# Expert pairs run one further, marks of the routing table batched in bfloat16, first gathers from the table itself

**Profiler page.** How to read it: one execution, slowest core, us unless ns; L and a number is a source line. 1 busy time by engine, 2 the same in 40 slices (tenths; PEclk the granted TensorE clock), 3 DMA queues, 4 the chain that set the end, 5 groups by cost and what they waited for, 6 DMA issues and landing times. The chain is left out here.

```text
span 1751.7 us, 30383 instructions
## 1 busy us (share of the span) xinstructions
PE 1536.8 (88%) x8720; PEld 1118.1 (64%) x8721; DVE 1158.8 (66%) x2321; ACT 896.1 (51%) x2052; POOL 914.6 (52%) x1101
## 2 busy tenths in 40 slices
PE   4799999999999999999946888999998838999984
PEld 4688888888888888888723555666655636444431
DVE  5788877778877789777726889888986673000000
ACT  4766677666777666777715433544334350322221
POOL 0244444444344444444445877787877216566653
PEclk9899999999999999999977999999999855999997
DMA  5222222222212222222234211222233184344442
GB/s 181 85 99 99 93 74 83 108 98 99 92 57 96 99 100 91 86 79 85 99 118 153 61 46 45 69 77 65 88 100 109 55 254 176 72 75 77 77 76 44
DMA packets 104506, 164.01 MB, mean 94 GB/s; under 512 B 30209, under 2 KB 56833, under 8 KB 104129
## 3 DMA queue, kind: packets, MB, share of 16 engines
q1 hardware_dynamic: 86224, 126.39, 22.1%
q0 software_dynamic: 9376, 19.55, 6.2%
q10 hardware_dynamic: 8784, 16.78, 2.6%
HBM read 125.91 MB, written 35.74 MB: 92 GB/s over the span
## 5 line engine op out<-in xcount | busy, mean ns | idle before, releaser
L1414 PE MATMUL conv_whole<-kv,toep 128*128 128x512 f32 x640 | 351.5, 631 | 24.1 <-DVE prods L1300 24.1
L819 PE MATMUL ring<-xn_hi,win_hi 128*128 128x256 f32 x1088 | 322.8, 297 | 14.7 <-ACT zs L454 9.6
L819 PE MATMUL ring<-xn_lo,win_hi 128*128 128x256 f32 x1088 | 308.5, 284 | 0.0
L819 PE MATMUL ring<-xn_hi,win_lo 128*128 128x256 f32 x1088 | 307.9, 283 | 0.0
L377 POOL TENSOR_TENSOR yz<-ysum,zs 128x256 f32<-128x256 f32 x128 | 103.2, 806 | 312.3 <-DVE ysum L712 312.3
L618 DVE SCALAR_TENSOR_TENSOR xc<-xraw,convw,xc 128x256 f32<-128x256 f32 x384 | 232.4, 670 | 0.0
L819 PEld LDWEIGHTS ring<-xn_hi,win_hi 128*128 128x128 f32 x1088 | 207.3, 191 | 37.0 <-issue 16.0
L1416 PEld LDWEIGHTS conv_half<-kv,toep 128*128 128x128 f32 x640 | 124.2, 194 | 158.4 <-issue 158.4
L819 PEld LDWEIGHTS ring<-xn_lo,win_hi 128*128 128x128 f32 x1088 | 208.5, 192 | 0.7
L819 PEld LDWEIGHTS ring<-xn_hi,win_lo 128*128 128x128 f32 x1088 | 207.6, 191 | 0.0
L487 ACT ACTIVATE mix<-mix,cum_neg 128x256 f32<-128x256 f32 (+1 forms) x512 | 183.8, 441 | 3.3 <-POOL mix L398 2.9
(11 more groups left out here) (254 smaller groups left out, 3339.9 us busy)
## 6 DMA issues: line engine op xcount, KB each, us to landing
mix<-sums SPq DMA_DIRECT2D x64, 768.0 KB, 5.8
xt<-in_x SPq DMA_DIRECT2D x16, 512.0 KB, 3.6
xr<-in_x SPq DMA_DIRECT2D x16, 512.0 KB, 3.7
x<-xr SPq DMA_DIRECT2D x16, 512.0 KB, 2.8
ke<-in_ctx SPq DMA_DIRECT2D x32, 256.0 KB, 4.0
toep<-padded SPq DMA_DIRECT2D x32, 256.0 KB, 3.8
xn<-xn_b ACTq DMA_DIRECT2D x32, 256.0 KB, 2.0
out<-x SPq DMA_DIRECT2D x32, 256.0 KB, 3.6
```

What stands on the lines that cost most here:

```text
L819: mm = nc.tensor.matmul(out, l[a], r[b], start=i == 0, stop=i == len(pairs) - 1)
L1414: nc.tensor.matmul(yw[lb][:], toep[:, u, (lb - mb) * P:(lb - mb + 1) * P], kv[:, u, mb, 0:WB], start=mb == 0, stop=mb == lb)
```

**Starting point.**

| what | value |
|---|---|
| median of the timed runs | 1757.89 us |
| the profiled execution's own time, its span | 1753.42 us, 1751.7 us |
| TensorE, VectorE, ScalarE, GpSimd busy | 88%, 66%, 51%, 52% |
| routing begins on VectorE, the table is read | 1409.05 us, 1469.85 us |
| first rows turned for the experts | 1477.05 us |
| additions begin, last but one pair to last pair in the loop | 1693.79, 1700.67, 1707.48 us |
| last product of TensorE, last addition issued | 1734.71 for 3.78 us, 1740.80 for 1.58 us |
| granted clock of TensorE, mean | 0.942 |

**Reference program.**

```python
logits = jnp.einsum('bsh,eh->bse', x, classifier_w)            # 12 = 8 routed + 4 that pass x on
probs = jax.nn.softmax(logits, axis=-1)
_, idx = jax.lax.top_k(probs + e_score_correction_bias, 2)
rw = jnp.take_along_axis(probs, idx, axis=-1) * 1.5
w_full = jnp.sum(jax.nn.one_hot(idx, 12) * rw[..., None], axis=-2)
act = jax.nn.silu(einsum('bsh,eih->bsei', x, gate_w)) * einsum('bsh,eih->bsei', x, up_w)
expert_out = jnp.einsum('bsei,ehi->bseh', act, down_w)
out = einsum('bse,bseh->bsh', w_full[..., :8], expert_out) + x * sum(w_full[..., 8:])
x = x + out                                                    # x here is the layernormed x
```

**Change tried.** The marks are made in batches of eight groups by instructions on bfloat16, all on VectorE, two batches deep; the token number is split into its group (0 to 31) and its row (1 to 128), with a product for each half in one matmul of 144 columns, and the halves are joined afterwards. The experts' numbers of the tiles are computed on GpSimd, the identity matrix is built in `route`. In `experts` the first two gathers and weighings take their indices straight from the table, each engine's loop runs for one pair of tiles more, and the code behind the loops is gone. The cut diff:

```diff
-        DEEP = 4
+        AT_ONCE, DEEP = 8, 2
...
+        is_place = sb("is_place", [P, DEEP, AT_ONCE, P], BF16)
+        is_tile = sb("is_tile", [P, DEEP, AT_ONCE, TILES], BF16)
+        worth = sb("worth", [P, DEEP, AT_ONCE, 2, TILES], BF16)
...
 @block.gpsimd (route)
+            nc.gpsimd.memset(rt["ident"][:], 0.0).then_inc(const_set, 1)
+            nc.gpsimd.affine_select(out=rt["ident"][:], ...)
-            for q in range(TOPK * NG):
-                if not on_gpsimd(q):
-                    continue
-                wait_for(pool, table_mm, q - DEEP + 1)
-                nc.gpsimd.tensor_scalar(is_place[:, q % DEEP, :], number[:], place_p[:, q:q + 1], None, ALU.is_equal)...
-                nc.gpsimd.tensor_scalar(is_tile[:, q % DEEP, :], number[:, 0:TILES], place_t[:, q:q + 1], ...)
+            pool.wait_ge(ends_ready, 1)
+            nc.gpsimd.tensor_scalar(total, tileno, ends[0:1, 0:1], None, ALU.is_ge).then_inc(tile_step, 1)
+            for e in range(1, NR - 1):
+                nc.gpsimd.tensor_scalar(one, tileno, ends[0:1, e:e + 1], None, ALU.is_ge).then_inc(tile_step, 1)
+                pool.wait_ge(tile_step, 2 * e)
+                nc.gpsimd.tensor_tensor(total, total, one, ALU.add).then_inc(tile_step, 1)
+                pool.wait_ge(tile_step, 2 * e + 1)
 @block.tensor (route)
             for q in range(TOPK * NG):
-                nc.tensor.matmul(table[:, 0:TILES], is_place[:, q % DEEP, :], is_tile[:, q % DEEP, :], start=q == 0,
+                g, u, i = q // AT_ONCE, q // AT_ONCE % DEEP, q % AT_ONCE
+                if i == 0:
+                    pe.wait_ge(marked_at, MARKS * (g + 1))
+                nc.tensor.matmul(table[:, 0:2 * TILES], is_place[:, u, i, :], worth[:, u, i, :, :].rearrange("p w t -> p (w t)"),
 @block.vector (route)
+            then(nc.vector.tensor_copy(number_b[:], number[:]))
+            then(nc.vector.tensor_copy(height_b[:], height[:].rearrange("p k h -> p (k h)")))
...
-            then(nc.vector.tensor_scalar(tilee[:], tileno, ends[0:1, 0:1], None, ALU.is_ge))
-            for e in range(1, NR - 1):
-                then(nc.vector.scalar_tensor_tensor(tilee[:], tileno, ends[0:1, e:e + 1], tilee[:], ALU.is_ge, ALU.add))
...
-            for q in range(TOPK * NG):   (the marks of VectorE, two tensor_scalar each)
+            then(nc.vector.tensor_copy(place_b[:], place_p[:]))
+            then(nc.vector.tensor_copy(tile_b[:], place_t[:]))
+            def against(numbers, keys, g, n):
+                a, b = numbers[:, 0:n], keys[:, g * AT_ONCE:(g + 1) * AT_ONCE]
+                return over(a, 0, [list(a.ap[0]), [0, AT_ONCE], [1, n]]), over(b, 0, [list(b.ap[0]), [1, AT_ONCE], [0, n]])
+            for g in range(BATCHES):
+                u = g % DEEP
+                wait_for(dve, table_mm, AT_ONCE * (g - DEEP + 1))
+                nc.vector.tensor_tensor(is_tile[:, u, :, :], *against(number_b[:], tile_b[:], g, TILES), ALU.is_equal)...
+                nc.vector.tensor_tensor(is_place[:, u, :, :], *against(number_b[:], place_b[:], g, P), ALU.is_equal)...
+                dve.wait_ge(marked_at, MARKS * g + 1)
+                _, high = against(number_b[:], height_b[:], g, TILES)
+                nc.vector.tensor_tensor(worth[:, u, :, 0, :], is_tile[:, u, :, :], high, ALU.mult)...
+                nc.vector.tensor_scalar(worth[:, u, :, 1, :], is_tile[:, u, :, :], within[:, 0:1], None, ALU.mult)...
...
+            then(nc.vector.tensor_copy(low_part[:], table[:, TILES:2 * TILES]))
+            then(nc.vector.scalar_tensor_tensor(found[:], table[:, 0:TILES], float(P), low_part[:], ALU.mult, ALU.add))
 @block.gpsimd (experts)
-            nc.gpsimd.memset(ident[:], 0.0).then_inc(const_set, 1)
-            pool.wait_ge(const_set, 1)
-            nc.gpsimd.affine_select(out=ident[:], ...)
+            def gather_first(t):
+                nc.gpsimd.indirect_dma_start(out=xg[:, t, :], ..., ap=rt["tokens"][:, t:t + 1]...)
-            for it in range(2):
-                for u in range(2):
-                    gather(2 * it + u, u, it)
-                    if it:
-                        weigh(u, u, 0)
+            for t in range(2):
+                gather_first(t)
+            for t in range(2):
+                weigh_first(t)
+                gather(2 + t, t, 1)
...
-            with nc.gpsimd.Fori(3, TILES // 2 + 1) as it:
-                with nc.gpsimd.If(it < more + 2):
+            with nc.gpsimd.Fori(3, TILES // 2 + 2) as it:
+                with nc.gpsimd.If(it < more + 3):
...
-            for u in range(2):
-                add(2 * more + u, u)
 @block.scalar (experts)
-            with nc.scalar.Fori(2, TILES // 2) as it:
-                with nc.scalar.If(it < more + 1):
+            with nc.scalar.Fori(2, TILES // 2 + 1) as it:
+                with nc.scalar.If(it < more + 2):
...
-            nc.scalar.copy(actt[:, 1, :, :]..., pa[1][:, 0:KF * P]).then_inc(a_taken, 1)
-            output(2 * more + 1, 1, more)
 @block.vector (experts)
-            each_used_pair(nc.vector, more_pairs(nc.vector), TILES // 2, body)
+            each_used_pair(nc.vector, more_pairs(nc.vector) + 1, TILES // 2 + 1, body)
 @block.tensor (experts)
-            each_used_pair(nc.tensor, more, TILES // 2, body)
-            turn_act(2 * more + 1, 1)
-            down(2 * more + 1, 1)
+            each_used_pair(nc.tensor, more + 1, TILES // 2 + 1, body)
```

More of the change, by code:

```diff
@@ L1487, in route @@
         ends = sb("ends", [P, NR])
+        starts = sb("starts", [P, NR])
         zeros = sb("zeros_r", [P, DM])
@@ L1491, in route @@
         place_t = sb("place_t", [P, TOPK * NG])
-        token = sb("token_r", [P, TOPK, NG])
+        height = sb("height_r", [P, TOPK, NG])
+        within = sb("within_r", [P, 1])
         number = sb("number_r", [P, P])
-        is_place = sb("is_place", [P, DEEP, P])
-        is_tile = sb("is_tile", [P, DEEP, TILES])
-        tilee = sb("tilee", [1, TILES])
+        number_b = sb("number_b", [P, P], BF16)
+        height_b = sb("height_b", [P, TOPK * NG], BF16)
+        place_b = sb("place_b", [P, TOPK * NG], BF16)
+        tile_b = sb("tile_b", [P, TOPK * NG], BF16)
+        is_place = sb("is_place", [P, DEEP, AT_ONCE, P], BF16)
+        is_tile = sb("is_tile", [P, DEEP, AT_ONCE, TILES], BF16)
+        worth = sb("worth", [P, DEEP, AT_ONCE, 2, TILES], BF16)
+        low_part = sb("low_part", [P, TILES])
+        found = sb("found", [P, TILES])
+        tilee = sb("tilee", [1, 2, TILES + 2])
         pp = ctx.enter_context(nc.psum_tensor("prefix", [P, 512], F32))
@@ L1506, in route @@
         step = sem("r_step")
-        marked_place, marked_pool, table_mm = sem("marked_place"), sem("marked_pool"), sem("table_mm")
+        marked_at, table_mm = sem("marked_at"), sem("table_mm")
+        ends_ready, tile_step = sem("ends_ready"), sem("tile_step")
         cleared = sem("cleared_r")
         weighed, w_stored = sem("weighed"), sem("w_stored")
-        ZERO_SHARE, PLACED = 24, 69
-        def on_gpsimd(q):
-            return q % 3 == 2
+        ZERO_SHARE = 26
+        BATCHES = TOPK * NG // AT_ONCE
+        MARKS = 4
+        TILE_STEPS = 1 + 2 * (NR - 2)
         block = ctx.enter_context(nc.Block())
@@ L1549, in _ @@
                            allow_small_or_imprecise_dtypes=True).then_inc(const_set, 1)
-            nc.gpsimd.iota(token[:], [[0, TOPK], [P, NG]], base=1, channel_multiplier=1,
+            nc.gpsimd.iota(height[:], [[0, TOPK], [1, NG]], base=0, channel_multiplier=0,
+                           allow_small_or_imprecise_dtypes=True).then_inc(const_set, 1)
+            nc.gpsimd.iota(within[:], [[0, 1]], base=1, channel_multiplier=1,
                            allow_small_or_imprecise_dtypes=True).then_inc(const_set, 1)
@@ L1553, in _ @@
                            allow_small_or_imprecise_dtypes=True).then_inc(const_set, 1)
-            pool.wait_ge(const_set, 7)
+            nc.gpsimd.memset(rt["ident"][:], 0.0).then_inc(const_set, 1)
+            pool.wait_ge(const_set, 9)
+            nc.gpsimd.affine_select(out=rt["ident"][:], in_=rt["ident"][:], compare_op=ALU.not_equal, fill=1.0, base=0,
+                                    pattern=[[-1, P]], channel_multiplier=1).then_inc(const_set, 1)
             nc.gpsimd.affine_select(out=before[:], in_=before[:], compare_op=ALU.is_gt, fill=0.0, base=0,
                                     pattern=[[1, P]], channel_multiplier=-1).then_inc(const_set, 1)
-            flat_token = token[:].rearrange("p k h -> p (k h)")
-            hold(pool, step, PLACED, pool_held)
-            for q in range(TOPK * NG):
-                if not on_gpsimd(q):
-                    continue
-                wait_for(pool, table_mm, q - DEEP + 1)
-                nc.gpsimd.tensor_scalar(is_place[:, q % DEEP, :], number[:], place_p[:, q:q + 1], None, ALU.is_equal).then_inc(marked_pool, 1)
-                nc.gpsimd.tensor_scalar(is_tile[:, q % DEEP, :], number[:, 0:TILES], place_t[:, q:q + 1], flat_token[:, q:q + 1],
```

(88 more changed lines are left out.)

**Predicted.** VectorE was taken to bound routing and GpSimd to pace the experts. Routing -7.3, first gathers -2.2 and ending +1.7 sum to -7.8 us; 7.4 was taken off 1757.9, predicting 1750.5 us, range 1745 to 1756.

**Effect.** The edit saved 0.61% of the run time.

The changed kernel takes 1746.06 us (median of 7 runs, 1743.49 to 1752.96) against 1757.64 us of the kernel before (7 runs, 1755.24 to 1762.48): a ratio of 0.9939, with a 95% interval of 0.9919 to 0.9958, so 10.7 us less by the ratio (the two medians alone lie 11.6 us apart). The forecast was 1750.5 us, 7.4 us less.

A forecast was written before the change was run, and what follows sets the result against it.

The forecast's parts named there:

- VectorE bounds routing: Routing, last place sum to finished table: VectorE is the limit, needing 32.0 us for 64 single marks shared by GpSimd and TensorE.
- The cost of the new batches: Routing's marks on VectorE: 3.1 us a batch, 24 us for eight with overlap, plus 2.3 us for TensorE's last eight products.
- the saving on the marks: Routing, last place sum to table: eight batches on VectorE instead of 64 single marks save 5.7 us.
- The expert numbers off VectorE: Routing: six steps of 281 ns, their start, cast and pair count leave VectorE, saving 2.9 us; conversions and joining add 1.3.
- The first gathers: Start of experts: each loses an index copy with its wait; the second gather starts 2.2 us sooner relative to the table.
- GpSimd paced the experts as said: Experts' loop after the second gather: GpSimd sets the pace at 13.7 us a pair, unchanged.
- The end was forecast 1.7 us longer: Experts' end: TensorE works an extra pair until 1736, unused passes follow until 1747.2 us; the ending is 1.7 us longer.
- routing's saving: Whole routing stage: it ends 7.3 us earlier, from marks and expert numbers, less conversions and joining.
- The way to a slower kernel: Step-zero operands make bfloat16 batches cost 32 us like single marks, ScalarE's unused passes add 5 us: about 1761 us.

**Why the prediction was right, and where it missed.**

The main cause of the 10.7 us (1757.64 to 1746.06 us, ratio 0.9939, 0.9919 to 0.9958) is the table of token numbers: from the last place sum to the first read of the table the trace shows 31.84 us before and 23.91 us after, 7.9 of the 10.5 us that the two traces differ by from routing's start on. Before, TensorE's f32 passes bounded this stretch. Two things together shortened it, and each was run alone:

| marks | f32 | bfloat16 |
|---|---|---|
| one at a time, on two engines | 31.84 us (TensorE busy 30.34) | 25.61 us (GpSimd busy 24.98) |
| eight at a time, on VectorE | 27.53 us (VectorE busy 24.31) | 23.91 us (VectorE busy 23.02) |

**"VectorE bounds routing" was wrong for the marks before.** The forecast read the 32 us as the time of 64 single marks on VectorE. TensorE was busy 30.3 of 31.84 us, at a granted clock of 0.50 (1.2 GHz), with two f32 passes for each product. The count of 128 for 64 products and the clock were both in the profile. With only the marks' tiles in bfloat16 the stretch fell to 25.6 us, and GpSimd's 42 marks of 0.6 us became the bound. In the trace of that kernel a 128x128 weight load has a median of 105 ns; with f32 marks it has 333 ns, both at clock 0.50. The Trainium skill, "TensorE: Matmul & The Clock Gate", section "Weight-path perf modes — Fast Weight Load (FWL) and DoubleRow", says that the fast weight load is on for 128 weights of a type other than FP32; these two medians agree with it. That the wrong reading did little harm to the number is in part luck: the forecast took the old 32.0 us as measured, whatever bounded them, and only had to price the new batches.

**The cost of the new batches was right, and a little too high.** 3.1 us a batch less some overlap, 24 us for eight, plus 2.3 us for the last products, were forecast. One batch follows another every 2.75 us, so 22.0 us, and the table was read 1.3 us after the last mark's end. The two-operand instructions came out as worked out from f32 rows: 755 ns for 576 columns (0.76 us forecast), 1222 ns for 1024 (1.22 us). Their type brings VectorE nothing: in f32 they take 750 and 1216 ns. The Trainium skill, "VectorE: DVE Perf Modes", section "What auto-detection actually checks", says that the doubled rate for two operands wants every tensor to be 16-bit with step one; here one operand repeats with step zero, and the equal times agree with it. Only the one-operand multiply gains, 367 ns against 510. Routing, up to the finished table, got 9.05 us shorter, not 7.3: the saving on the marks, forecast at 5.7 us, is the term that was sized too small.

**The expert numbers off VectorE** were to save 2.9 us, with 1.3 us added for conversions and joining. Ahead of the marks 1.6 us were saved, with 0.5 us of conversions already in it. Some of VectorE's instructions took longer there than before, for example 510 instead of 424 ns for 256 columns; GpSimd was at work on the expert numbers at that time, but that this was the reason was not tested.

**The first gathers** were to start 2.2 us sooner relative to the table. The second one gained 1.5 us, and the first addition 2.1 us. Of these, 0.8 us came from TensorE's clock, which rose during the first tile's gate and up products, so that they took 5.2 us instead of 6.0. That part is luck: in the other traces with the same first gathers they took from 4.3 to 5.7 us. From there GpSimd paced the experts as said: 227.4 us before and 228.1 us after for 33 tiles.

**The end was forecast 1.7 us longer; it is 0.1 us longer, and the path given was wrong.** The forecast had TensorE work on its extra pair until 1736 us, pass over its unused passes until 1747.2 us, and the end come 6.2 us behind that, as it had come behind the last added rows at about 1745.5 us. It started from a gather at 1719.18 us as the last useful one, but that gather is for tile 37, and the data end with tile 35. In the changed kernel TensorE's last product ends at 1729.25 us; with 11.2 us for its unused passes it would be done at about 1740.5 us (an estimate), 4.5 us ahead of the span's end at 1745.0 us. The engine that ends last is GpSimd: its last weighing ends at 1733.2 us, and behind it stand nothing but its own unused passes, about 9.8 us, and about 2 us more.

With the marks of before and the whole new experts stage the end is 28.1 us instead of 30.5, so the extra pair gains 2.4 us there. In the changed kernel this was eaten: GpSimd's unused passes, which cost 7.5 us before, cost 9.8 us with the shorter routing code ahead of them. The 9.8 us were read from a kernel like the changed one but with the closing work behind the loops. Twenty-eight idle instructions on GpSimd ahead of the loop took the loss away: the end fell from 30.6 to 28.1 us, and the 33 tiles ahead of it from 228.05 to 225.8 us, so that the kernel takes 1742.18 us, ratio 0.9914 (0.9897 to 0.9931). That code ahead of the loop sets this is shown; by what mechanism is not. The 2 us between the end of the passes and the end of the span are worked out (11.8 less 9.8), as no row shows the passes' end. The extra pair's own gain in the changed kernel, 1.1 us against closing work behind the loops, comes from the traces alone; the timed runs can't tell it from none.

So the total was 3 us too small because two terms missed in the same direction: routing's saving was 1.75 us too small, and the end's loss 1.6 us too large. The pace of the 33 tiles, 0.6 us slower, took a little back. The forecast's own terms add up to 7.8 us; it took 7.4 without giving a reason.

**The way to a slower kernel**, bfloat16 batches as dear as the single marks, didn't come: 23.9 against 31.8 us.

**What to carry to other kernels.**

Before a stretch is put down to the engine that makes the operands, set each engine's busy time against the stretch, with the granted clock and the number of passes beside it: here TensorE was busy for 95% of it, and it was the bound, though VectorE's instructions looked many. A type of half the width may pay on another engine than the one whose instructions are rewritten; here TensorE gained, and VectorE only on its one-operand multiply. Where a loop with many unused passes stands on the path to the end, its cost can change with code ahead of it that has nothing to do with it, so compare the idle time of those passes, and the time of a used pass, between versions before the loop's new form is praised or blamed.

**What the runs showed of the hardware that was not expected.**

- The 18 unused passes of GpSimd's loop took 7.48 us (0.42 us each) where the routing code ahead was the long one, and 9.82 us (0.55 us each) where it was the short one. Where the passes end the program, the same two values show as 9.4 or 11.8 to 11.9 us from the last weighing's end on: 28 idle instructions more on GpSimd moved the changed kernel from the dear to the cheap value, 14 (one run) didn't.
- The used passes of the same loop changed with it: 33 tiles took 228.05 us in the changed kernel and 227.65 us with 14 idle instructions more, but 225.8 us with 28, and 225.9 us with the old marks' code ahead of the same experts stage.
- TensorE's granted clock stayed at 0.50 in the stretch of the marks in the kernel before, though TensorE was busy for 30.34 of 31.84 us there. With eight f32 marks at a time it was 0.50 until 1446 us and 1.00 from 1447 us on, with TensorE busy without a break from 1443 us. Why it rose in the one and not in the other isn't shown.
